# Moving VectorE's reciprocal roots behind the places and the low halves in the routing stage of a mixture-of-experts kernel

## The diff under test

In the period loop of VectorE's program the call that computes the reciprocal roots moves down by six lines, behind the places, the low rows and the low half of a weight piece. Nothing else differs.

```diff
--- before.py
+++ after.py
@@ -1203,14 +1203,14 @@
                     stats1(part_at(n, "stats1"))
                 if part_at(n, "max1") is not None:
                     max1(part_at(n, "max1"))
-                if n:
-                    rstds(n)
                 if part_at(n, "places") is not None:
                     places(part_at(n, "places"))
                 if part_at(n, "low_rows") is not None:
                     low_rows(part_at(n, "low_rows"))
                 if part_at(n, "halves") is not None:
                     low_half(4 * part_at(n, "halves"))
+                if n:
+                    rstds(n)
                 if part_at(n, "gate_max") is not None:
                     gate_max(part_at(n, "gate_max"))
                 if part_at(n, "picks") is not None:
```

## The computation

```python
x = x + L0_xattn(layernorm(x), ctx, W, b)      # 4096 tokens of 256, 77 context rows
x = x + L0_ffn(layernorm(x), w_router, w1, b1, w2, b2)
x = x + L1_xattn(ctx, ctx, layernorm(x), Wk, Wv, bv, Wq, bq, Wo, bo)
x = x + L1_ffn(layernorm(x), w_gate, w_up, w_down)

def layernorm(x, eps=1e-05):
    m, v = mean(x), var(x)
    return (x - m) / sqrt(v + eps)

def L0_ffn(x, w_router, w1, b1, w2, b2):       # 8 experts, 2 of them for each token
    probs = softmax(x @ w_router)
    topk_w, topk_idx = top_k(probs, 2)
    weights = sum(topk_w[..., None] * one_hot(topk_idx, 8), axis=1)
    h = gelu(einsum('te,ieh->tih', x, w1) + b1)
    return sum((einsum('tih,ihe->tie', h, w2) + b2) * weights[..., None], axis=1)
```

## Baseline

| | |
|---|---|
| time, median of 3 runs | 816.22 us (814.89 to 816.55) |
| profiled execution, its own time | 813.51 us |
| its span | 811.7 us |
| PE busy | 704.5 us, 87% |
| DVE busy | 567.1 us, 70% |
| ACT busy | 513.4 us, 63% |
| POOL busy | 360.0 us, 44% |
| mean granted TensorE clock | 0.88 |

### One profiled run, no edit

The page is one execution under the profiler, slowest core; times in us unless marked ns, Lnnn a source line. Parts: engine busy times, 40 slices in busy tenths (PEclk is TensorE's granted clock), DMA queues, the critical chain, the costliest instruction groups (busy, mean ns, idle before and its releaser), DMA issues.

```text
span 811.7 us, 18208 instructions
## 1 busy us (share of the span) xinstructions
PE 704.5 (87%) x5190; PEld 565.7 (70%) x5240; DVE 567.1 (70%) x1663; ACT 513.4 (63%) x992; POOL 360.0 (44%) x644
## 2 busy tenths in 40 slices
PE   5688757852799999999999999999999999998665
PEld 3557646742688888888788887877887887885322
DVE  3769888774466644455778688688778778776884
ACT  4677666531344533545778777777877877875865
POOL 1543777767232223445453453543544544535310
PEclk9895565555899999999999999999999999999767
DMA  7646566322567956324343543543443444434223
GB/s 252 196 148 209 175 211 210 131 99 101 149 168 200 209 92 108 53 42 72 55 72 75 87 76 64 91 76 71 82 74 74 80 74 77 76 47 72 60 64 80
DMA packets 154575, 88.31 MB, mean 109 GB/s; under 512 B 104925, under 2 KB 149616, under 8 KB 154482
## 3 DMA queue, kind: packets, MB, share of 16 engines
q1 hardware_dynamic: 139889, 67.95, 33.7%
q0 software_dynamic: 14304, 18.92, 13.7%
q10 hardware_dynamic: 288, 0.27, 0.1%
HBM read 33.50 MB, written 31.32 MB: 80 GB/s over the span
## 4 chain that ended last, share of the span: by engine, by line
PE 66%; DVE 15%; ACT 5%; issue 5%; DMA 4%; POOL 4%; SPq 1%; ACTq 0%; DVEq 0%; POOLq 0%
PE ps L1484 64%; DMA xa<-in_x 3%; DVE nt L1088 2%; PE ps L1487 2%; DVE stat L1063 2%; POOL x_rows L667 1%; DVE hm L1346 1%; ACT xn L731 1%; POOL sent L639 1%; DVE rows L1117 1%; DVE nt L1094 1%; DVE w1l L1124 1%; DMA stage<-in_L_ffn_w 1%; DVE nt L1093 1%; DVE nt L1095 1%
## 5 line engine op out<-in xcount | busy, mean ns | idle before, releaser
L667 POOL DMA_INDIRECT x_rows<-by,meta x78 | 125.3, 1606 | 281.5 <-ACT by L860 255.7
L1484 PE MATMUL ps<-bxT,w1h 128*128 128x256 f16 x1248 | 208.2, 274 | 8.2 <-issue 8.2
L1484 PE MATMUL ps<-w2h,hidh 128*128 x624 | 171.3, 274 | 0.0
L1484 PE MATMUL ps<-w2h,hidl 128*128 x624 | 171.0, 274 | 0.0
L1484 PE MATMUL ps<-w2l,hidh 128*128 x624 | 171.0, 274 | 0.0
L1484 PE MATMUL ps<-bxT,w1l 128*128 128x256 f16 x624 | 170.9, 274 | 0.0
L849 ACT ACTIVATE hid<-ps,bcols 128x256 f32<-128x256 f32 x312 | 127.1, 468 | 49.8 <-PE ps L1484 47.5
L1260 DVE CAST hidh<-hid 128x512 f16<-128x512 f32 x156 | 69.3, 444 | 104.7 <-ACT hid L849 56.0
L1484 PEld LDWEIGHTS ps<-bxT,w1h 128*128 x1248 | 120.8, 98 | 30.0 <-issue 8.3
L1262 DVE TENSOR_TENSOR hidl<-hid,hidh 128x512 f16<-128x512 f32 x156 | 108.0, 692 | 5.4
L639 POOL DMA_INDIRECT sent<-rows,x_slot x64 | 66.7, 1042 | 40.9 <-DVE x_slot L1170 22.1
(11 more groups left out here) (201 smaller groups left out, 1310.3 us busy)
## 6 DMA issues: line engine op xcount, KB each, us to landing
stage<-in_L_ffn_w SPq DMA_DIRECT2D x32, 512.0 KB, 5.3
xa<-in_x SPq DMA_DIRECT2D x8, 512.0 KB, 5.0
x_rows<-xa SPq DMA_DIRECT2D x8, 512.0 KB, 6.3
xe_all<-x_rows SPq DMA_DIRECT2D x16, 256.0 KB, 2.9
out<-xe_all SPq DMA_DIRECT2D x16, 256.0 KB, 2.4
sent<-zrow SPq DMA_DIRECT2D x9, 265.0 KB
xe_all<-in_L_ffn_w_gate SPq DMA_DIRECT2D x4, 512.0 KB, 5.4
xe_all<-in_L_ffn_w_up SPq DMA_DIRECT2D x4, 512.0 KB, 5.4
```

The source lines that it names most:

```text
L667: g.indirect_dma_start(x1_rows, bass.IndirectOffsetOnAxis(tail_ids(meta[n % 2][:], U32)[:, h, :], 0), by[:, h, :], None, compute_op=ALU.ad ...
L1484: return nc.tensor.matmul(out_, lhsT, rhs, start=first, stop=last)
```

## A guess before measuring

A loop of GpSimd and VectorE was taken to bind each 20.3 us period; once opened, another loop of about 19.3 us binds. 4.5 us gained, 4.8 lost and 2.5 gained make 2.2 us less: 814.0 us, range 810.5 to 818.5.

## On the chip

The kernel now needs 0.68% less time.

The changed kernel takes 809.43 us (807.72 to 810.85, 6 runs) against 815.17 us for the kernel before, measured beside it (6 runs): ratio 0.9932, 95% interval 0.9919 to 0.9946. It is 5.7 us faster. The prediction had 814.0 us with a range from 810.5, so the direction was right and the size less than half of what came.

The account below looks back on a forecast made before the run.

Parts of the forecast that it names:

- Four periods of 19.3 us, 4.5 us gained: Fifth period's maximum to the end of the ninth's stand: 81.7 us becomes four periods of 19.3, 77.2; 4.5 us gained.
- About 2.4 us lost in each of two early periods, 4.8: Earlier periods with little or no stand: later normalisation delays gates and attention, about 2.4 us lost in each of two.
- At the last places nothing else holds them, 2.5 gained: At the last places only the roots hold them, so moving the roots behind them gains 2.5 us.
- The other side, VectorE's picks running into GpSimd's low halves: VectorE's pick work, moved some 2 us later, hits GpSimd's low halves; stands up to 6 us in several periods; 823 us.

## Afterwards

### Why the prediction of a small gain was wrong in its size

The prediction had 2.2 us gained; 5.7 came. The cause of the gain is the one that was forecast. Before the change GpSimd and VectorE waited for each other in a loop: GpSimd's row sends needed VectorE's places, the places stood behind the roots, and the roots' first operation stood (3.8 to 4.2 us in each of four periods) until GpSimd's low halves, which follow its sends, were done. In the kernel before (start us, us, engine, line, operation, [idle before <-releaser]):

```profile
123.18 0.17 DVE L1170 SCALAR_TENSOR_TENSOR x_slot<-ex,rk 128x8 uint32<-128x8 f32 x1
...
123.62 1.73 POOL L639 DMA_INDIRECT sent<-rows,x_slot  x1 [3.30 <-DVE x_slot L1170]
```

GpSimd waited 3.30 us for the places (L1170) before its sends. With only the places moved ahead of the roots, the low rows and low half left behind them, the kernel took 800.39 us against 815.15, 14.8 us less; with the places last and the low rows and low half ahead of the roots it took 830.69 us, 15.5 more. With one of GpSimd's subtractions done twice, 2.13 us more work in each period, the kernel before lost 8.7 us, and its places moved 1.9 us further apart. So the loop set the period, and it is the places' position that opens it.

Term by term, from the two traces (the sum was 4.5 gained, 4.8 lost, 2.5 gained; a period is named by its number from the first, and its maximum is that of the scores, L1054):

- **"Four periods of 19.3 us, 4.5 us gained."** The term that failed most. From the maximum of the fifth period to that of the ninth the changed kernel takes 74.1 us (82.25 to 156.33), not 77.2. Before the change the same stretch, up to the end of the ninth period's stand, took 81.6 us (79.37 to 160.98), so 7.5 us are gained. The step was mis-sized in two ways. A period takes 18.9 us and not 19.3: the 16.5 us to which 2.8 were added came from a period in which VectorE's statistics had waited 0.38 us for the load of the next input, and in the changed kernel that wait is gone. And the last of the four takes 17.5, since the ninth period has no statistics of a next input, which the sum had overlooked. In the kernel before:

```profile
78.89 0.48 DVE L1054 TENSOR_REDUCE nmax<-ps 128x4 f32<-128x308 f32 x1
...
134.46 1.41 DVE L1063 BATCH_NORM_STATS2 stat<-xa 128x6 f32<-128x256 f32 x4 [0.38 <-DMA xa<-in_x]
...
156.77 4.21 DVE L1088 TENSOR_SCALAR nt<-mv 128x4 f32<-128x4 f32 x1
```

- **"About 2.4 us lost in each of two early periods, 4.8."** The fifth period's maximum comes 3.4 us later (82.25 against 78.89). The maxima of the third, fourth and fifth period are later by 1.05, 1.40 and 3.36 us: the fourth period costs 2.0 us, near the forecast, but the second only about 1.2 and the third 0.3. In the kernel before, the chain of waits of those two runs through other things, the load of a weight piece that lands at 27.5 us and 6.4 us of TensorE's products (44.80 to 51.20), so a part of the roots' delay costs nothing; this is read from the chain and not tested. The premise that these periods had little or no stand was wrong: operations of the roots stood 1.95, 2.04 and 2.11 us in the second, 2.05 in the third and 2.07 in the fourth. The changed kernel has stands of about 2 us there too (2.10, 2.08 and 2.09 us).
- **"At the last places nothing else holds them, 2.5 gained."** The places of the tenth period do come 2.4 us sooner after the ninth's maximum or stand, but 1.1 us is lost again on the way to the first GELU: the last of the eight row sends took 3.71 us to land in place of 2.45, and ScalarE's cast of the last rows waits for it. With the roots late in the tenth period only, the kernel took 815.42 us against 814.53, 0.9 us more, and there the landing grew from 2.45 to 4.12 us. This step failed: it ended the sum at the places and didn't follow the chain through the landing and the cast of the last rows. The longer landings coincide with a 16 KB transfer of instructions; that this is their cause is not shown.
- **The other side, VectorE's picks running into GpSimd's low halves.** It didn't come in the periods it was meant for: in the seventh the last pick operation ends at 112.37 and GpSimd's low halves begin at 113.08, a margin of 0.7 us. One pick operation of the fourth period stood about 1.9 us, in both kernels alike.

Together: 7.5 - 3.4 + 2.4 - 1.1 = 5.4 us (5.5 before rounding), which is the shift of the first GELU from 211.3 to 205.8 us; the medians differ by 5.7. The errors partly cancelled: 3.0 and 1.4 us too little on the first two terms, 1.2 us too much on the third.

The same account says what the change costs. It moves the roots behind three things, of which one needed it. The low rows and low half in front of the roots put some 2.3 us into the new longest chain of each period: 18.9, 18.9, 18.9 and 17.5 us, where the kernel with only the places moved runs 16.6, 17.3, 17.7 and 16.1. That one took 800.39 us, 9 us less than the changed kernel.

### What to carry to other kernels

When two engines share something that only one can hold, look for the operation whose end coincides with the other engine's end, and ask what the other engine was waiting for before that. Here VectorE stood on GpSimd because GpSimd had started late, and it had started late because VectorE let it go late. In a software pipeline put the few short operations that release another engine first, ahead of anything that may stand; move only those, since an operation placed ahead of a chain that feeds two more engines lengthens the period once the loop is open: here the low rows and the low half made four periods 6.3 us longer together. And count each term only up to the next thing that ends the chain: here places that came 2.4 us sooner gave 1.3 us back in the landing of the sends.

### What the runs showed of the hardware

- A stand can outlast the GpSimd operation that it began under. In the kernel before L1088 came at 116.36, inside the second of three subtractions in a row, and ended at 120.27 with the third. It needn't: in the second period VectorE got one operation through between two such subtractions. L1088 ended at 25.13 with the first, and only the next operation stood for the second:

```profile
22.97 4.21 POOL L622 TENSOR_TENSOR w2l<-stage,w2h 128x1024 f16<-128x1024 f32 x2
23.18 1.95 DVE L1088 TENSOR_SCALAR nt<-mv 128x4 f32<-128x4 f32 x1
...
25.16 2.04 DVE L1089 TENSOR_SCALAR nt<-nt 128x4 f32<-128x4 f32 x1
```

  No run tells what decides between the two. With one subtraction done twice and a semaphore wait between the two, one operation of the roots ran in the gap (0.17 us), and a later one stood 2.10 us.
- Not every VectorE operation stands. While GpSimd subtracted, the maxima (a reduction from PSUM, 0.48 us), the statistics (1.4 us for four) and the product of the picks with the ranks (0.21 us, one input in PSUM) ran at their usual times; the roots, the low rows (2.88 us in place of 1.22) and the places' last operation (0.82 us and even 3.71 us in place of 0.17, both inputs in SBUF) stood. By the Trainium skill, page "SBUF — State Buffer", section "Who interferes with whom", an operation with two SBUF inputs contends with a GpSimd instruction that reads SBUF, and one with at most one SBUF input outside the two-port modes does not. The low rows, the places and the three that ran agree. The roots' first operation, which has a single SBUF input and stood up to 4.21 us, fits only if it ran in a two-port mode, and no row here shows the mode.
- The last of the eight row sends of the tenth period took 2.4 to 2.46 us from issue to landing in five of the eight kernels traced, and 3.71, 4.12 and 4.14 us in three (the changed kernel, and the two with the roots late from the tenth or from the sixth period on). In these three, and in none of the five, a 16 KB transfer of instructions (0.95 to 1.48 us) ran while that send's packets moved, and the last of them ended 1.1 to 1.5 us behind the rest. No run moved the transfer by itself.
